# A token tower, linear attention and a slot mixture in one kernel: two programs joined, the opening and the attention loop reordered

**Profile.** The page is one execution under the profiler, slowest core; times in us unless marked ns, Lnnn a source line. Parts: engine busy times, 40 slices in busy tenths (PEclk is TensorE's granted clock), DMA queues, the critical chain, the costliest instruction groups (busy, mean ns, idle before and its releaser), DMA issues. The chain is left out here.

```text
span 783.8 us, 11261 instructions
## 1 busy us (share of the span) xinstructions
PE 651.2 (83%) x3918; PEld 548.1 (70%) x3918; DVE 487.9 (62%) x1099; ACT 401.0 (51%) x961; POOL 260.0 (33%) x234
## 2 busy tenths in 40 slices
PE   0467999999889999976774688687899799999995
PEld 0345777777778778766763588655777599999992
DVE  5478998889898799757874255525466332333333
ACT  2657666667676666335732488645455232222220
POOL 5746566766765566300111222212000011111110
PEclk9968989899998898796986589989799799999998
DMA  8300001000000000000000200033500179899962
GB/s 209 61 0 2 6 20 31 11 26 1 31 12 6 0 1 1 1 0 1 0 1 0 61 1 2 0 90 92 222 1 1 35 229 308 291 325 322 333 197 90
DMA packets 24024, 59.17 MB, mean 75 GB/s; under 512 B 5792, under 2 KB 12960, under 8 KB 23968
## 3 DMA queue, kind: packets, MB, share of 16 engines
q1 hardware_dynamic: 19616, 53.69, 21.5%
q0 software_dynamic: 4352, 4.77, 3.0%
HBM read 53.68 MB, written 1.57 MB: 70 GB/s over the span
## 5 line engine op out<-in xcount | busy, mean ns | idle before, releaser
L686 DVE SCALAR_TENSOR_TENSOR uc<-u,pc,uc 128x512 f32<-128x512 f32 x96 | 84.5, 941 | 12.5 <-ACT uc L427 12.5
L1409 DVE SCALAR_TENSOR_TENSOR ac<-mm,b1b,gl 128x128 f32<-128x128 f32 x128 | 36.1, 345 | 84.3 <-ACT gl L1240 84.2
L1240 ACT ACTIVATE gl<-mm,b1b 128x128 f32<-128x128 f32 x128 | 36.5, 368 | 98.3 <-PE mm L1584 98.3
L1105 POOL DMA_DIRECT2D oall<-osb x32 | 22.2, 692 | 193.5 <-DVE osb L1401 191.6
L169 PE MATMUL mm<-uchi,whi_z 128*128 128x512 f32 (+1 forms) x160 | 77.5, 484 | 3.1 <-ACT dec L463 3.0
L169 PE MATMUL mm<-uchi,wlo_z 128*128 128x512 f32 (+1 forms) x160 | 74.2, 464 | 0.0
L308 ACT ACTIVATE xn<-X,nb,rs 128x192 f32<-128x192 f32 x80 | 37.3, 537 | 60.1 <-DVE nb L498 60.1
L1578 PE MATMUL mm<-sl2T,w1b 128*128 128x128 f32 x512 | 64.0, 279 | 1.9 <-DVE sl2T L1388 1.5
L1578 PEld LDWEIGHTS mm<-sl2T,w1b 128*128 128x128 f32 x512 | 62.6, 195 | 2.7 <-DVE sl2T L1388 1.9
L169 PE MATMUL mm<-hhi,whi_u 128*128 128x512 f32 x96 | 42.4, 442 | 20.1 <-DVE hhi L177 10.8
L1596 PE MATMUL op<-w2b,ac 128*128 128x192 f32 x256 | 50.2, 339 | 0.2 <-DVE ac L1409 0.2
(11 more groups left out here) (265 smaller groups left out, 1738.3 us busy)
## 6 DMA issues: line engine op xcount, KB each, us to landing
w1b<-w SPq DMA_DIRECT2D x32, 768.0 KB, 8.9
w2b<-w SPq DMA_DIRECT2D x32, 384.0 KB, 5.0
wsl<-wsl SPq DMA_DIRECT2D x8, 576.0 KB, 4.5
b2b<-b SPq DMA_DIRECT2D x32, 96.0 KB, 7.2
oall<-osb POOLq DMA_DIRECT2D x32, 96.0 KB, 7.6
wst_z<-wz SPq DMA_DIRECT2D x4, 576.0 KB, 4.7
wst_u<-wu SPq DMA_DIRECT2D x4, 384.0 KB, 3.9
out<-X SPq DMA_DIRECT2D x8, 192.0 KB, 1.9
```

Source lines behind the costliest of these rows:

```text
L686: dv.scalar_tensor_tensor(out=o, in0=u[r, p, h, :, k:k + S], scalar=pc[r, l, h, W1 + k - 1:W1 + k], in1=o, op0=ALU.mult, op1=ALU.add).then ...
L1105: pl.dma_start(oall[row_of(k):row_of(k) + NB * (MN - 1) + 1:NB], osb[:, k % 2, :]).then_inc(s[f"st_o{k % 2}"], 16)
L1240: ac.activation(gl[:, n % 2, c, :], MM[2 * (n % 2) + 1][:, c * P:(c + 1) * P], ACT.Gelu_apprx_tanh, bias=b1b[:, k, HID // P + c:HID // P + ...
L1409: dv.scalar_tensor_tensor(out=ac2[:, n % 2, c, :], in0=MM[2 * (n % 2)][:, c * P:(c + 1) * P], scalar=b1b[:, k, c:c + 1], in1=gl[:, n % 2, ...
```

**Old kernel.**

| what | value |
|---|---|
| median of three runs | 781.08 us |
| profiled execution, own time | 785.5 us |
| profiled execution, span | 783.8 us |
| TensorE (PE) matmuls busy | 651.2 us, 83% |
| VectorE (DVE) busy | 487.9 us, 62% |
| ScalarE (ACT) busy | 401.0 us, 51% |
| GpSimd (POOL) busy | 260.0 us, 33% |
| mean granted TensorE clock | 0.886 of full |
| GpSimd, low half of the gate (L275), 128x512 | 1722 ns each |
| GpSimd, low half of the convolution (L287), 64x512 | 2746 ns each |
| VectorE busy in 350 to 370 us, 370 to 390, 390 to 410 | 16.38, 14.32, 14.86 us of 20 |
| TensorE busy in the same three stretches | 10.95, 15.90, 16.09 us of 20 |
| 16 DMA engines, share busy in 10 to 20 us | 0.98 |

**Reference program.**

```python
x = embedding[tokens] + pos_enc[:S][None]
for l in range(L):
    x = _block(x, ...)            # layernorm, u/v, conv of 4 taps, decay/B/C, scan, gate, Wout
...
q = (jax.nn.elu(x @ Wq) + 1.0) * scale
k = jax.nn.elu(x @ Wk) + 1.0
v = x @ Wv
forget = jax.nn.sigmoid(x @ Wf + bf)
log_f = jnp.log(jnp.clip(forget, 1e-06, None))
log_f_cum = jnp.clip(jnp.cumsum(log_f, axis=1), -20.0, 20.0)
exp_neg = jnp.exp(-log_f_cum)
exp_pos = jnp.exp(log_f_cum)
kv = k[..., :, None] * v[..., None, :]
Mstate = exp_pos[..., None] * jnp.cumsum(exp_neg[..., None] * kv, axis=1)
z = exp_pos * jnp.cumsum(exp_neg * k, axis=1)
h = jnp.einsum('blm,blmd->bld', q, Mstate) / (jnp.einsum('blm,blm->bl', q, z)[..., None] + 1e-06)
x = x + layernorm(h) @ Wo
...
xn = _l2norm(x) * scale * gamma_in            # groups of 64 tokens
logits1 = jnp.einsum('bGgd,esd->bGges', xg, phi)
disp1, comb1 = softmax over tokens, softmax over slots
slots = jnp.einsum('bGgd,bGges->bGesd', xg, disp1)    # then second level, experts, combination
```

**Patch.**

`mixture` is called first and hands back two things: a table of its functions for single chunks (`first`), and `run_mixture`, which appends the rest of the mixture to the same block of programs. The barriers and the clearing of semaphores are gone. The first mixture chunk (`rows`, `gain`, `turn`, `high`, `low`, `by_slot`, `by_token`, `max_disp`, `max_comb`) is called inside the attention loops.

```diff
-        used = blocks(nc, A, keep)
-        nc.all_engine_barrier()
-        nc.clear_and_free_semaphores(used)
-        nc.all_engine_barrier()
-        mixture(nc, A, out, keep)
+        blocks(nc, A, out, keep)
```

Opening, loads and VectorE:

```diff
-            for k in "uzo":
+            sp.dma_start(wst["u"][:], A["wu"][0]).then_inc(s["dw_u"], 16)
+            sp.wait_ge(s["gat0"], 16 * TPC)
+            for k in "zo":
                 sp.dma_start(wst[k][:], A["w" + k][0]).then_inc(s["dw_" + k], 16)
+            sp.wait_ge(s["gat1"], 16 * TPC)
             sp.dma_start(bout[:], A["bout"][0]).then_inc(s["dw_b"], 16)
...
-            for k in "uzo":
-                low_w(dv, k, 0)
-            dv.wait_ge(s["ac_aw"], 1)
-            dv.tensor_tensor(awlo[:], awst[:], awhi[:].bitcast(F32), ALU.subtract).then_inc(s["dv_aw"], 1)
-            dv.wait_ge(s["ld_f"], 96)
+            low_w(dv, "u", 0)
+            dv.memset(lim[0:MQ, :, 1:], EXP_M20).then_inc(s["pl_ac"], 1)
+            dv.memset(lim[MQ:P, :, 1:], -EXP_20).then_inc(s["pl_ac"], 1)
+            dv.memset(lim[0:MQ, :, 0:1], 1.0).then_inc(s["pl_ac"], 1)
+            dv.memset(lim[MQ:P, :, 0:1], -1.0).then_inc(s["pl_ac"], 1)
+            dv.memset(fg[0:MQ, :, :, 0:1], 0.0).then_inc(s["pl_ac"], 1)
+            dv.memset(fg[MQ:P, :, :, 0:1], RESET).then_inc(s["pl_ac"], 1)
...
+            norm_first(0)
+            dve_nb(dv, 0)
+            norm_first(1)
+            low_w(dv, "z", 0)
+            dve_hlo(dv, 0)
+            dve_nb(dv, 1)
+            norm_first(2)
+            low_w(dv, "o", 0)
...
+                if i == 0:
+                    dve_nb(dv, 2)
                 if i <= STEPS:
                     dve_hlo(dv, i + 1)
+                if i == 0:
...
+                    place(3)
+                    dv.wait_ge(s["init_x"], NC)
+                    dv.wait_ge(s["ac_aw"], 1)
+                    dv.tensor_tensor(awlo[:], awst[:], awhi[:].bitcast(F32), ALU.subtract).then_inc(s["dv_aw"], 1)
+                if i == STEPS + 1:
+                    dv.wait_ge(s["pl_ac"], 11)
+                    dve_keys(dv, 0)
```

Attention, VectorE's scans (four a chunk, now one with the sign of the lower half turned and a column that resets it between sequences), and GpSimd's clamps and low parts:

```diff
-                for r, op in ((MQ, ALU.min), (0, ALU.max)):
-                    for b in range(BPC):
-                        w = slice(b * S, (b + 1) * S)
-                        dv.tensor_tensor_scan(cum[r:r + MQ, w], fg[r:r + MQ, w], lim[r:r + MQ, :], 1.0,
-                                              ALU.mult, op).then_inc(s["dv_cum"], 1)
...
+                dv.tensor_tensor_scan(flat(cum[:]), flat(fg[:, p]), flat(lim[:]), -1.0, ALU.mult, ALU.max
+                                      ).then_inc(s["dv_cum"], 1)
...
+            def clamp(a):
...
+                    if n == 0:
+                        pl.wait_ge(s["ac_f"], 2 * a + (1 if a % 2 == 0 else 2))
+                        pl.tensor_scalar(f[0:MQ], f[0:MQ], FMIN, None, ALU.max).then_inc(s["pl_cl"], 1)
+                    elif n == 1:
+                        pl.wait_ge(s["ac_f"], 2 * a + (2 if a % 2 == 0 else 1))
+                        pl.tensor_scalar(f[MQ:P], f[MQ:P], 1.0, 1.0 / FMIN, ALU.add, ALU.min).then_inc(s["pl_cl"], 1)
+                    else:
+                        pl.wait_ge(s["ac_eq"], a + 1)
+                        pl.tensor_scalar(e, e, 1.0, None, ALU.min).then_inc(s["pl_cl"], 1)
...
+            def low_out(a):
+                pl.wait_ge(s["ac_hhi2"], a + 1)
+                if a:
+                    pl.wait_ge(s["pe_ao"], 2 * a)
+                low("dv_h2lo", a, h2hi, h2lo[:], h2f)
```

TensorE's loop after it (`fg` and `eqk` have two buffers now, and the keys of chunks 0 and 1 are made inside the last step of the tower):

```diff
+                if i == STEPS + 1:
+                    pe_keys(pe, 0)
+                    pe_tr(pe, STEPS + 2)
...
             for a in range(NC + 1):
...
+                    match(a)
+                if a == 0:
+                    values(0)
+                    values(1)
+                    pe_tr(pe, STEPS + 3)
+                if a == 3:
+                    first["turn"](pe, 0)
+                    mix(3)
+                if a >= 1:
+                    turn_out(a - 1)
+                if 1 <= a and a + 1 < NC:
                     values(a + 1)
...
+                if a < 3:
+                    mix(a)
                 if a + 2 < NC:
+                    pe_keys(pe, a + 2)
+                if a == NC:
+                    first["by_slot"](pe, 0)
+                    first["by_token"](pe, 0)
                 if a >= 1:
                     out_proj(a - 1)
```

More of the change, by code:

```diff
@@ L261, in pool_lnx, with low_gate @@
                 pl.wait_ge(s["dv_lx"], a + 1)
[L262 to L270, removed]
+                pl.tensor_tensor(lnx[:, 1, c], lnx[:, 0, c], mhalf[:, 0:TPC], ALU.pow).then_inc(s["pl_lx"], 1)
+            def low_gate(i):
+                p = i % 2
                 pl.wait_ge(s["ac_sghi"], i + 1)
@@ L288, in _ @@
                 pl.wait_ge(s["dv_uclo"], 2 * i + 2)
+            for i in range(STEPS):
+                c, l, p = i % NC, i // NC, i % 2
+                pl.wait_ge(s["ac_xn"], TPC * (i + 1))
+                pl.wait_ge(s["dw_b"], 16 * (i // NC + 1))
+                xx = X[:, TPC * c:TPC * (c + 1), :]
+                pl.tensor_tensor(xx, xx, bout[:].unsqueeze(1).broadcast_to([P, TPC, D]), ALU.add).then_inc(s["bou"], 1)
+                if i:
+                    low_gate(i)
+                    pool_rs(i + 2)
+                    low_conv(i)
+                else:
+                    low_conv(i)
+                    low_gate(i)
@@ L291, in _ @@
             pool_rs(STEPS + 2)
+            clamp(0)
             pool_rs(STEPS + 3)
[L293 to L297, removed]
-                if a >= 1:
-                    pool_lnx(a - 1)
+            clamp(1)
+            for a in range(NC + 1):
+                if a >= 2:
+                    pool_lnx(a - 2)
+                if a >= 1:
+                    low_out(a - 1)
+                if a < NC:
+                    pl.wait_ge(s["dv_v2"], a + 1)
+                    if a:
+                        pl.wait_ge(s["dv_s2"], a)
+                    pl.tensor_tensor(rs2[:], v2[:], mhalf[:, 0:TPC], ALU.pow).then_inc(s["pl_rs2"], 1)
+                if a + 2 < NC:
+                    clamp(a + 2)
+                if a == 0:
+                    pl.wait_ge(s["pe_av"], 4)
+                    pl.wait_ge(s["ac_hhi"], STEPS + 4)
+                    low("dv_hlo", STEPS + 3, hhi[:, 1], hlo[:, 1], hf)
+                if a == 2:
+                    first["gain"](pl, 0)
@@ L300, in _ @@
+            first["gain"](pl, 1)
             pool_lnx(NC - 1)
@@ L394, in act_att @@
                     ac.copy(h2hi[:], h2f[:]).then_inc(s["ac_hhi2"], 1)
-                if a + 2 < NC:
-                    act_h(ac, STEPS + 2 + a)
+                    if a + 2 < NC:
+                        act_exps(ac, a + 2)
+                    if a + 2 == NC - 1:
+                        ac.activation(spare[:], ones[:, 0:1], ACT.Exp)
+                    if a == 2:
+                        first["rows"](ac, 0)
         @block.scalar
@@ L505, in dve_hlo @@
             split(dv, "dv_hlo", hhi[:, j % 2], hlo[:, j % 2], hf)
-        count = [0]
+        count = keep["chain"] = [0]
         def link(ins):
@@ L574, in norm @@
                 dv.tensor_scalar(v2[:], rr[:], EPS, None, ALU.add).then_inc(s["dv_v2"], 1)
+                if a == 1:
+                    first["blank"](dv)
+                if a >= 2:
+                    first["shift"](dv, a - 2)
                 dv.wait_ge(s["pl_rs2"], a + 1)
@@ L604, in dve_att @@
                                          ALU.mult).then_inc(s["dv_as"], 1)
-                if a + 1 < NC:
[L606 to L613, removed]
+                if a == 0:
+                    dve_nb(dv, STEPS + 3)
+                    dve_hlo(dv, STEPS + 2)
+                if a == 3:
+                    first["low"](dv, 0)
+                if a + 1 < NC:
+                    dve_keys(dv, a + 1)
                 if a < NC:
                     norm(a)
+                if a == NC:
+                    first["shift"](dv, 2)
+                    first["max_disp"](dv, 0)
+                    first["max_comb"](dv, 0)
                 if a >= 1:
@@ L655, in place, with norm_first @@
                                  ALU.add).then_inc(s["init_x"], 1)
-            for c in range(2):
+            def norm_first(c):
                 place(c)
@@ L867, in out_proj, with match @@
                         r.then_inc(s["pe_ao"], 1)
-            keys(0)
-            values(0)
+            def match(a):
+                m = 2 * (a % 2)
+                if a >= 2:
+                    pe.wait_ge(s["dv_xa"], 2 * (a - 1))
+                pe.wait_ge(s["dv_qp"], a + 1)
+                pe.wait_ge(s["dv_kp"], a + 1)
+                for b in range(BPC):
+                    q = lambda l0, l1: qp[:, a % 2, b * S + l0:b * S + l1]
+                    k = lambda l0, l1: kp[:, a % 2, b * S + l0:b * S + l1]
+                    pe.matmul(MM[m + b][:, 0:P], k(0, P), q(0, P), start=True, stop=True)
+                    pe.matmul(MM[m + b][:, 2 * P:3 * P], k(0, P), q(P, S), start=True, stop=True)
```

(100 more changed lines are left out.)

1247 lines of the change are left out of this document (599 added, 648 removed).

**Effect.** The edit saved 4.1% of the run time.

The kernel after the change took 749.27 us (median of 4 runs, 747.21 to 752.75), beside 781.23 us for the kernel before: a ratio of 0.9591, 95% interval 0.9546 to 0.9635, so 32 us or 4.1% less. The forecast was 741 us with a range of 730 to 756; the time lies within it, 8 us above the forecast. The profiled execution has a span of 751.0 us, the longest of the four that were timed.

A forecast was written before the change was run, and what follows sets the result against it. The prediction saw a one-core chain through every stage as the bound, so savings count only where a stage's last wait shortens. 781 - 9 (opening) - 18 (attention) - 14 (seam) = 740 us; it forecast 741 us, range 730 to 756.

The forecast's parts named there:

- the opening: Start of the kernel up to the first convolution: gathers first and fills moved away, counted as 9 us saved.
- attention: Attention stage: lighter VectorE over three chunk intervals plus an earlier first masking product, together 18 us saved.
- the seam: Last residual sum to first dispatch transposes, 18.5 us: first mixture chunk prepared inside attention, counted as 14 us saved.
- The 59 MB: Expert stage: 59 MB stream in there, and the stage is not changed.
- squeezed into attention: Between attention and mixture: mixture work moved into attention was deducted from the saving, leaving 14 us.
- The embeddings were to be there 6 us earlier: Opening: with the gathers first, embeddings of chunk 0 should be there about 6 us earlier.
- VectorE loses about 4 us a chunk: 12 us over three intervals, less 2: Attention: one scan, clamps and splits on GpSimd save 12 us, less 2 for GpSimd being slower.
- The strongest rival: Attention: GpSimd's in-order queue limits each chunk, intervals grow to about 33 us, 790 us total; no separate chance given.
- The earlier start: Attention's start: chunk 0's gates and keys before the last tower update bring the first masking product about 8 us earlier.
- The chance of 0.95 for "faster": Whole kernel: probability 0.95 that the change makes it faster by over 0.5%.

**Why the prediction was right, and where it was wrong.**

The prediction took 781 us and subtracted 9 us for the opening, 18 us for attention and 14 us for the seam between attention and the mixture. That makes 740 us; 741 was forecast. The time fell by 32 us to 749.27 us, within the range of 730 to 756. The three terms came out at 10.6 us (up to the last tower scan), 6.4 us and 17.8 us, and 2.0 us were lost after the seam. So attention gave 11.6 us less than counted, and part of that was made up by luck: the seam gave 3.8 us more and the stretch before attention 1.6 us more. (The 59 MB that the prediction gave to the expert stage are what the DMA moves in the whole execution, 59.17 MB; it bears on no term.)

**The main cause.** The gain is work put beside other work at three places where TensorE stood waiting: with the first mixture chunk taken out of attention again the kernel took 768.2 us, with the first two chunks' gates and keys taken out of the tower's last step 759.4 us, with the old opening 761.4 us. The kernel before took 783.4 us beside these three, and by the ratios the losses against the full change are 16, 9 and 8.5 us, each uncertain by some 4 to 5 us. With all three undone at once it took 0.999 of the time before the change (interval 0.9947 to 1.0034), though the single scan, GpSimd's clamps and the program without barriers were still in it.

**The seam was right in kind and too small.** I counted 14 us; it was 17.8 us, from 18.5 us between the last residual sum and the first transposes to 0.7 us. With the barriers away and the overlap undone it is 14.7 us, so 3.8 us were the barriers and 14.0 us the overlap. (The 3.8 us are read from the seam alone: with the barriers away and the three places undone, the time was 0.1% less, uncertain by 0.4%.) I had deducted some 4 us for what is "squeezed into attention"; attention did not grow by it, since the logits of the first mixture chunk (25 matmuls) ran at 402.2 to 406 us, in the time in which TensorE waits for the high and low parts of the last output.

**The opening was right in sum:** 9 us counted, 8.4 us measured at the first tower scan (mean of three executions with the old opening less mean of five with the new one), and 8.5 us in time with the opening alone undone. Its parts were less right. The embeddings were to be there 6 us earlier; their positions were added 3.6 us earlier for chunk 0, 4.7 us earlier for chunk 1 and 1.9 us later for chunk 2. The first convolution started 5.7 us earlier, the second 8.4 us, and what that second step consists of was not in the count.

**Attention was wrong, and the step that failed is named in the prediction: "VectorE loses about 4 us a chunk: 12 us over three intervals, less 2".** The size per chunk was right in VectorE's own account: with the clamps and four scans back, three clamps and four scans take 3.8 us where the one scan takes 1.22 us, and the low parts of the output took another 1.4 us, 4.0 us together. But the 10 us came out as 0.2 us, since the intervals did not move: 49.1 us from first to last masking product before, 48.9 us after, 49.5 us with clamps and scans back on VectorE, 49.3 us with the low parts back. With all of VectorE's relief kept and opening, early keys and seam undone, attention took 93.4 us, 92.2 before. I took an engine that was busy 14 to 16 us of 20 for the limit. What was shown in its place is that VectorE's clamps and scans are not what an interval waits for. What it does wait for is read from the trace, a round over the PSUM banks: the score matmuls of chunk a+2 write PSUM banks that the output product of chunk a uses, so they wait until its residual sum has read them. The timeline of the kernel after, VectorE and TensorE, shows the handing over:

```profile
370.14 0.55 DVE L731 TENSOR_TENSOR X<-mm,X 128x384 f32<-128x384 f32 x1
371.07 0.56 DVE L731 TENSOR_TENSOR X<-mm,X 128x384 f32<-128x384 f32 x1 [0.38 <-PE mm L174]
...
373.20 1.02 DVE L708 TENSOR_TENSOR ast<-mm,mask 128x384 f32<-128x384 f32 x2
...
371.68 0.49 PE L1006 MATMUL mm<-qp,kp 128*128 128x128 f32 x2 [0.65 <-DVE X L731]
...
385.81 0.49 PE L1006 MATMUL mm<-qp,kp 128*128 128x128 f32 x2 [1.20 <-DVE X L731]
```

From a chunk's masking product to its residual sum it takes 30.1 and 31.2 us before the change (chunks 0 and 1), 31.8 and 30.9 us after it, 31.7 and 31.6 us with clamps and scans back. Two chunks share a round, so an interval is half of it and somewhat more, 16.3 us on average. No run gave the chunks more banks, so what that would bring is not shown. Parts of the chain of waits that ended last, in the kernel after:

```profile
354.09 0.60 ACT eqk L432
...
354.71 1.45 ACT hf L392 x2
...
357.23 1.63 ACT xn L462 x4
...
358.90 1.97 PE tp L1019 x8
360.87 2.83 PE op L174 x20
...
372.87 1.71 ACT xn L462 x4
...
374.63 1.09 PE tp L1019 x8
...
377.97 0.49 ACT vs L444
...
380.77 0.16 DVE den L664
...
382.68 1.02 POOL rs L355
...
384.82 0.94 DVE X L731 x2
...
385.81 0.49 PE mm L1006 x2
```

No clamp and no scan stands in it, and so it does not matter on which engine they run. The wait for the banks lies on this chain once, for chunk 3 (384.8 to 385.8 us); ahead of chunk 2 the chain passes through ScalarE and TensorE instead. VectorE does stand in it from 380.8 to 384.8 us, with the norm of chunk 2 and the wait for GpSimd's power in it: in VectorE's program the residual sum of chunk 1 comes behind that norm, in the kernel before too (388.1 and 404.5 us, each straight behind a norm). In the first part VectorE has chunk 0's norm factors at 353.9 us, and ScalarE comes to them at 357.1, after the exponentials of chunk 2 and the rows of chunk 3: the deeper order puts work of later chunks ahead of the output that frees the banks. That these orders, ScalarE's and VectorE's, keep the round at 31 us is argued from the chain; no run changed them, and so it stays open how much another order would give.

The strongest rival, GpSimd as the limit with intervals of 33 us, did not come: GpSimd's three clamps of a chunk took some 5 us and its two low parts 2.6 us, and the intervals stayed at 16.3 us on average.

**The earlier start was right in size and partly lost.** I counted 8 us; from the last tower scan to the first masking product it went from 23.5 to 14.5 us, 9.0 us. The reason given for it, keys before the last tower update, holds for half of this: with that placing alone undone the stretch is 19.0 us, so 4.5 us hang on it, and 3.1 us more between the first and the last masking product (52.0 us instead of 48.9). What gives the other 4.5 us stays open. At the last residual sum 6.4 us are left, since the tail from last masking product to last sum grew from 19.6 to 22.4 us. In that tail GpSimd makes the low parts twice, 2.6 us each, where VectorE took 1.4 us; yet with them back on VectorE the tail did not shrink (the last norm then waits in VectorE's queue). So the tail's 2.8 us are not shown to come from GpSimd.

**What was given back lies within the scatter.** From the transposes to the end the kernel after takes 340.6 us in its profile, 338.6 before, and six other executions of the same instructions 336.2 to 341.6. The difference sits in the slots' second level: from the first load of the experts' large weights to the eighth it takes 71.7 us in four profiles (the kernel before among them), 73.6 to 73.7 us in two and 78.3 us in two (the kernel after and the one with the old opening). Windows of the kernel after (start and end, length, busy us of PE, PEld, DVE, ACT, POOL, granted TensorE clock, DMA share, GB/s):

```profile
500.00:510.00 10.00, 6.93 (x32) 4.19 (x30) 5.94 (x17) 4.42 (x18) 2.72 (x3) 0.94 0.06 18
510.00:520.00 10.00, 7.84 (x34) 7.09 (x35) 3.48 (x8) 1.82 (x8) 0.89 (x3) 0.50 0.64 237
520.00:530.00 10.00, 10.00 (x42) 8.12 (x40) 3.79 (x9) 5.58 (x30) 0.00 (x0) 0.50 0.48 197
530.00:540.00 10.00, 10.00 (x44) 8.47 (x43) 5.16 (x11) 3.40 (x14) 0.00 (x0) 0.52 0.01 2
540.00:550.00 10.00, 9.69 (x65) 7.31 (x64) 5.65 (x12) 5.92 (x26) 0.00 (x0) 1.00 0.01 2
```

and of the kernel before over the same work, 39 us later:

```profile
549.00:559.00 10.00, 7.05 (x34) 6.46 (x35) 4.27 (x10) 1.81 (x8) 0.89 (x3) 0.60 0.65 241
559.00:569.00 10.00, 9.60 (x63) 8.00 (x61) 5.99 (x15) 6.23 (x31) 0.00 (x0) 0.88 0.47 194
569.00:579.00 10.00, 9.53 (x67) 7.37 (x67) 7.35 (x16) 5.34 (x22) 0.00 (x0) 1.00 0.01 2
```

TensorE falls to the lower of its two levels (0.50 of full, 1.2 GHz) in both, after a stretch with waits (in slices of 2 us: 2.4 us busy of 6 in the kernel before, 1.1 of 4 in the kernel after). The clock is at 0.50 for some 10 us in the kernel before and some 31 us in the kernel after, where TensorE is busy without a gap in the last 20 of them and does 42 and 44 matmuls in 10 us where it did 63 and 67. It falls in all eight profiles: for some 31 us in the two with 78.3 us, for some 10 to 17 us in the other six. Two kernels with the same instructions in this part (clamps back on VectorE, and low parts back) take 71.7 and 71.7 us, so the instructions of the change alone do not decide it; why the clock stays low for longer in two profiles is open. The long fall goes with the profiled execution being the longest of its four, 752.75 us here and 763.88 us with the old opening.

The chance of 0.95 for "faster" is borne out by the seam alone: 18.5 us of waiting ahead of one chunk's work is readable from two rows, and it gave half of the gain.

**What to carry to other kernels.**

Where a stage ends in barriers or one chunk's hand-over from engine to engine, put the next stage's first chunk into the last waits of the stage before; read the price from the last instruction of the one to the first steady instruction of the other. Before an engine is relieved inside a pipelined loop, look for the round that frees the buffer of the chunk after next: where its length over the chunks in flight comes near the interval (here 31 us over two, and intervals of 16.3), test first whether a lighter engine moves the interval at all; here it did not, though that engine was busy 14 to 16 us of 20. Undo several parts together as well as singly, since only that shows what the remaining parts are worth.

**What was not expected of the hardware.**

**GpSimd's clamps.** A clamp of 64x512 took 1.48 to 1.94 us on GpSimd and 0.41 to 0.43 us on VectorE, one of 128x512 mostly 1.50 us and 0.40 to 0.43 us, so 3.5 times as long and more. The subtraction with two inputs, 128x512, took 1.26 us and 0.69 us, 1.8 times. The Trainium skill (GPSIMD Engine Reference, 4.1 Engine selection) says of GpSimd that it is about half as fast with two inputs and "1-input is roughly line-rate". The first agrees with the 1.8; the second is not what these rows show. It cost nothing that could be measured here (ratio 0.9591, and 0.9597 with the clamps and scans back on VectorE).

**The scan.** One scan of 514 columns took 1.22 us, two of 256 columns 1.29 us (half of 2.57), and the product into `kp`, with about as many columns (512), 0.69 us. The Trainium skill (DVE: opcode table, instruction layouts, handler registers and perf-mode slots, 6. Datapath and trigger behaviour) states that the scan program runs at half throughput, with which 1.22 against 0.69, a factor of 1.8, roughly agrees. The height of the tile cost nothing in these rows: 2.4 us per 1000 columns with 128 partitions, 2.5 us with 64, and that is where the one scan gains.

**Work of VectorE and GpSimd beside each other.** The same scan took 1.22 and 1.23 us twice and 1.64 to 1.67 us twice, the latter when a GpSimd clamp started within 0.05 us of it; the product into `kp` took 1.65 instead of 0.69 us beside a GpSimd subtraction. In the tower GpSimd's 64x512 subtraction took 3025 ns on average after the change and 2746 ns before. VectorE's clamp of 128x512, back on that engine, once took 1.42 instead of 0.41 us beside a GpSimd subtraction. No run isolated this.
